# Attention by domain: products of a quarter array for T and the values, x loaded in two batches, gamma and beta once a block

**Trace summary.** One profiled execution on the slowest core, in us unless ns is written; L12 is line 12 of the kernel. 1 busy time (PEld: TensorE's weight loads), 2 busy tenths in 40 slices (PEclk: granted clock), 3 DMA queues, 4 the chain that ended last, 5 costly groups with the idle time before them and its releaser, 6 DMA issues.

```text
span 8421.7 us, 288439 instructions
## 1 busy us (share of the span) xinstructions
PE 8107.8 (96%) x91083; PEld 7204.0 (86%) x91083; DVE 6155.1 (73%) x10882; ACT 6153.4 (73%) x12245; POOL 6049.8 (72%) x6948
## 2 busy tenths in 40 slices
PE   6999999999999999999999999999999999999995
PEld 4888888888888888888888888888888888888884
DVE  5677777777777777777777777777777777777775
ACT  2777777777777777777777777777777777777773
POOL 1577777777777777777777777777777777777776
PEclk8999999999999999999999999999999999999997
DMA  1444444444444445444444444444444444444442
GB/s 46 109 132 134 132 133 132 134 132 135 131 135 130 134 132 135 131 134 132 133 133 132 133 132 132 132 133 132 134 131 134 132 134 132 133 132 134 132 126 78
DMA packets 1899855, 1080.88 MB, mean 128 GB/s; under 512 B 1600560, under 2 KB 1811896, under 8 KB 1899827
## 3 DMA queue, kind: packets, MB, share of 16 engines
q1 hardware_dynamic: 1783667, 639.34, 29.8%
q0 software_dynamic: 116160, 441.18, 18.0%
HBM read 238.21 MB, written 216.28 MB: 54 GB/s over the span
## 4 chain that ended last, share of the span: by engine, by line
PE 68%; DMA 12%; SPq 11%; issue 4%; ACT 3%; DVE 1%; POOL 1%; ACTq 0%; POOLq 0%; DVEq 0%
PE ps_t L731 15%; PE ps_s L773 12%; PE ps_y L742 11%; DMA a_sb<-a_tab 11%; PE ps_v L790 10%; PE ps_y L797 6%; PE ps_xt L754 5%; PE ps_pt L783 5%; SPq L275 5%; PE ps_bk L764 3%; SPq L282 3%; ACT xt L651 3%; SPq L264 2%; PE ps_y L695 0%; ACTq L651 0%
## 5 line engine op out<-in xcount | busy, mean ns | idle before, releaser
L356 POOL TENSOR_TENSOR e_sb<-e_sb,sm 100x500 f32<-100x500 f32 x1650 | 1850.2, 1121 | 1251.7 <-DVE sm L552 1243.4
L564 DVE TENSOR_REDUCE mx<-ps_s 100x10 f32<-100x500 f32 x1650 | 1115.2, 676 | 1538.4 <-PE ps_s L773 1426.0
L731 PE MATMUL ps_t<-xt,a_sb 128*128 (+1 forms) x6600 | 1695.2, 379 | 139.0 <-DMA a_sb<-a_tab 138.1
L773 PE MATMUL ps_s<-xbd,t_sb 128*100 128x100 f32 x16500 | 1777.9, 255 | 0.0
L790 PE MATMUL ps_v<-wv,xbd 128*100 128x64 f32 x16500 | 1678.8, 249 | 0.0
L773 PEld LDWEIGHTS ps_s<-xbd,t_sb 128*100 128x100 f32 x16500 | 1604.7, 168 | 37.6
L671 ACT ACTIVATE e_sb<-e_sb 100x500 f32<-100x500 f32 x1650 | 1022.6, 620 | 818.4 <-DVE e_sb L569 774.2
L790 PEld LDWEIGHTS ps_v<-wv,xbd 128*100 128x100 f32 x16500 | 1587.0, 168 | 0.0
L658 ACT ACTIVATE pt_sb<-ps_pt 100x500 f32<-100x500 f32 x1650 | 968.5, 587 | 818.7 <-PE ps_pt L783 735.1
L731 PEld LDWEIGHTS ps_t<-xt,a_sb 128*128 128x128 f32 x6600 | 1228.7, 190 | 387.6 <-issue 256.0
L742 PEld LDWEIGHTS ps_y<-pt_sb,vbd 100*64 100x64 f32 x33000 | 1095.5, 137 | 531.0 <-issue 529.8
(11 more groups left out here) (105 smaller groups left out, 9317.9 us busy)
## 6 DMA issues: line engine op xcount, KB each, us to landing
a_sb<-a_tab SPq DMA_DIRECT2D x1650, 128.0 KB, 2.1
xbd<-xt SPq DMA_DIRECT2D x3300, 62.5 KB, 2.2
yst<-yt SPq DMA_DIRECT2D x330, 625.0 KB, 4.0
xin<-in_x,x_idx POOLq DMA_INDIRECT x660, 3.9
out_y<-o_sb,o_idx POOLq DMA_INDIRECT x660
gb_sb<-gb_scratch,g_idx POOLq DMA_INDIRECT x330, 3.8
xt<-in_w_q SPq DMA_DIRECT2D x1, 128.0 KB, 3.0
g_tab<-gdom_scratch SPq DMA_DIRECT2D x5, 6.4 KB
```

The costliest lines, as they stand in the source:

```text
L356: nc.gpsimd.tensor_tensor(v, v, r, ALU.mult).then_inc(S["e_norm"], 1)
L564: nc.vector.tensor_reduce(out=mx[0:TOK, b, :], in_=sv, axis=AX_X, op=ALU.max).then_inc(S["max_done"], 1)
L731: last = nc.tensor.matmul(ps_t[:, h * HW_:(h + 1) * HW_], a_sb[:, u, h, :, :].rearrange("p s e -> p (s e)"), xt[:, pairs(c), :].rearrange( ...
L773: last = nc.tensor.matmul(ps_s[0:TOK, q * TOK:(q + 1) * TOK], t_sb[:, BUF3[b], q, :, :].rearrange("p h i -> p (h i)"), xbd[:, b, q, :, :]. ...
```

**Timings so far.**

| what | before |
|---|---|
| median of three runs | 8423.83 us (8422.12 to 8425.48) |
| profiled execution, span in its trace | 8423.83 us, 8421.7 us |
| TensorE busy (matmul) | 8107.8 us, 96% |
| VectorE, ScalarE, GpSimd busy | 6155.1 us, 6153.4 us, 6049.8 us (72 to 73%) |
| granted TensorE clock, mean | 0.989 of full speed |
| DMA, mean over the span | 128 GB/s |

**Computes.**

```python
B, F, E, H, D = 16384, 50, 64, 2, 8          # HD = 32
idx = domain_ids - 1
k = split_heads(inputs @ W_key); v = split_heads(inputs @ W_Value)
q = split_heads(einsum('bfe,beo->bfo', inputs, W_Query_domains[idx]))
attn = softmax(q @ k^T / sqrt(HD))           # 50 x 50 for each sample and head
out = relu(merge_heads(attn @ v) + inputs @ W_Res)
out = (out - mean) * rsqrt(var + 1e-6) * ln_scale[idx] + ln_bias[idx]
```

**Modification.** T and the values become products of 64x64 quarters of the array, with operands that start at partition 0 or 64 and outputs in partitions 0 or 64 on. For T the table of A loses its zeros (half its size), and a second, swapped copy `xsw` of x is loaded. Softmax rows get a pitch of 64 elements, so the transposes have 114 rows for 100 (`ROWS`). x is loaded for three and then for two chunks at a time, and gamma and beta once a block. The softmax transposes move to the head of a step with T behind them, the scores move ahead of the values, and ScalarE evicts in that order. The x transposes come in three lumps through one bank in place of two through two.

```diff
+ROWS = E + F
-XT_LUMPS = [(0, 5), (5, 5)]
+XT_LUMPS = [(0, 4), (4, 3), (7, 3)]
+X_LOADS = [(0, 3), (3, 5)]
+X_LOAD_OF = [0, 0, 0, 1, 1]
...
+def over_blocks(eng, windows, body):
+    for lo, hi, on in windows_to_spans(windows):
+        t = lo
+        while t < hi:
+            first = (t - 12) % ITS == 0 and "ln" in on
+            n = (hi - t) // ITS
+            if first and n > 1:
+                with eng.Fori(0, n) as i:
+                    for r in range(ITS):
+                        body(i * ITS + (t + r), on | {"block"} if r == 0 else on)
+                t += n * ITS
+            else:
+                body(t, on | {"block"} if first else on)
+                t += 1
...
-        a_tab = sb("a_tab", [P, D, H, 2, E])
+        a_tab = sb("a_tab", [P, D, H, E])
+        xsw = sb("xsw", [P, U, PC, F])
-        e_sb = sb("e_sb", [P, U, W])
+        e_sb = sb("e_sb", [P, U, 2 * PC, E])
...
@@ SyncE
+            def load_x(t, g):
+                lo, hi = X_LOADS[g]
+                p0 = chunk(t, lo) % (U * ITS * 2) * PC
+                for s in range(2):
+                    mine, other = slice(s * E, (s + 1) * E), slice((1 - s) * E, (2 - s) * E)
+                    px = bass.ds(p0, (hi - lo) * PC)
+                    sp.dma_start(xbd[mine, lo:hi, :, s, :].rearrange("p u q j -> p (u q) j"), xt[mine, px, :]
+                                 ).then_inc(xb_in[g], 16)
+                    sp.dma_start(xsw[mine, lo:hi, :, :].rearrange("p u q j -> p (u q) j"), xt[other, px, :]
+                                 ).then_inc(xb_in[g], 16)
...
-                        if u == 0 and "xt_on" in on:
-                            sp.wait_ge(S["xt_ev"], t * 2)
-                        ge(sp, S["s_mm"], c - 4)
-                        ge(sp, S["v_mm"], c - 4)
-                        for s in range(2):
-                            r = slice(s * E, (s + 1) * E)
-                            sp.dma_start(xbd[r, u, :, s, :], xt[r, pairs(c), :]).then_inc(xbd_in[u], 16)
-                    if u == 0 and "bk" in on:
+                    if "front" in on and u == 1:
+                        sp.wait_ge(S["xt_ev"], t // ITS * (ITS * 3))
+                        sp.sem_inc(S["sp_go"], 1)
+                        ge(sp, S["v_mm"], (t - 5) * U - 2)
+                        load_x(t, 0)
+                    if u == 3 and "bk" in on:
...
+                    if "front" in on and u == 4:
+                        ge(sp, S["v_mm"], (t - 5) * U)
+                        load_x(t, 1)
...
@@ ScalarE
+            def x_out(t, g, on):
+                f0, nf = XT_LUMPS[g]
+                act.wait_ge(S["xt_mm"], t * 3 + g + 1)
...
+                nc.scalar.activation(
+                    xt[:, bass.ds(t // ITS % 2 * NP, NP), bass.ds(t % ITS * FI + f0, nf)],
+                    ps_xt[:, 0:nf * NP].rearrange("p (f q) -> p q f", f=nf), ACT.Copy).then_inc(S["xt_ev"], 1)
...
+                    if "xt" in on and u == 3:
+                        x_out(t, 0, on)
+                    if "xt" in on and u == 4:
+                        x_out(t, 2, on)
+                    if "xt" in on and u == 3:
+                        x_out(t, 1, on)
...
                         for s in range(2):
+                            r = slice(s * E, s * E + F)
                             last = nc.scalar.activation(
-                                vbd[0:TOK, b, :, :, s, :],
-                                ps_v[0:TOK, 0:PC * E].rearrange("p (q h d) -> p q h d", q=PC, h=H),
-                                ACT.Copy, scale=vmask[0:TOK, s:s + 1])
+                                vbd[r, b, :, :, s, :],
+                                ps_v[r, 0:PC * E].rearrange("p (q h d) -> p q h d", q=PC, h=H), ACT.Copy)
...
@@ TensorE
+            def x_turn(t, g):
+                f0, nf = XT_LUMPS[g]
+                ge(pe, S["xt_ev"], t * 3 + g)
+                for f in range(nf):
+                    last = nc.tensor.transpose(ps_xt[:, f * NP:(f + 1) * NP],
+                                               xint[0:NP, f0 + f, :, :].rearrange("p s e -> p (s e)"),
+                                               ident[0:NP, 0:NP])
+                last.then_inc(S["xt_mm"], 1)
...
                         pe.wait_ge(a_in[u], (t - 4) * 16)
+                        pe.wait_ge(xb_in[X_LOAD_OF[u]], (t - 4) * 64)
                         ge(pe, S["t_ev"], c)
-                        for h in range(H):
-                            last = nc.tensor.matmul(ps_t[:, h * HW_:(h + 1) * HW_],
-                                                    a_sb[:, u, h, :, :].rearrange("p s e -> p (s e)"),
-                                                    xt[:, pairs(c), :].rearrange("p q f -> p (q f)"),
-                                                    start=True, stop=True)
...
+                    if lagged(on, u, 3):
+                        c, b = chunk(t, u, 3), (u - 3) % U
+                        pe.wait_ge(S["e_norm"], c + 1)
+                        ge(pe, S["pt_ev"], c)
+                        e = e_sb[0:TOK, b, :, :].rearrange("p g j -> p (g j)")
+                        for q in range(PC):
+                            last = nc.tensor.transpose(
+                                ps_pt[0:ROWS, q * TOK:(q + 1) * TOK], e[:, q * 2 * E:q * 2 * E + ROWS],
+                                ident[0:TOK, 0:TOK])
+                        last.then_inc(S["pt_mm"], 1)
+                    if "front" in on:
+                        for r, e in ((0, 0), (1, 1), (0, 1), (1, 0)):
+                            k = slice(r * E, (r + 1) * E)
+                            xs = xbd[k, u, :, e, :] if r == e else xsw[k, u, :, :]
+                            last = nc.tensor.matmul(ps_t2[e * E:(e + 1) * E, r, 0:HW_], a_sb[k, u, r ^ e, :], xs,
+                                                    start=True, stop=True)
                         last.then_inc(S["t_mm"], 1)
...
+                        for q in range(PC):
+                            for s in range(2):
+                                k = slice(s * E, (s + 1) * E)
+                                last = nc.tensor.matmul(ps_v[s * E:s * E + F, q * E:(q + 1) * E],
+                                                        xbd[k, b, q, s, :], wv[k, :], start=True, stop=True)
+                        last.then_inc(S["v_mm"], 1)
...
-                        for q in range(PC):
-                            last = nc.tensor.matmul(ps_v[0:TOK, q * E:(q + 1) * E],
-                                                    xbd[:, b, q, :, :].rearrange("p s j -> p (s j)"), wv[:, :],
-                                                    start=True, stop=True)
-                        last.then_inc(S["v_mm"], 1)
...
+                        if u == 3 and "xt_on" in on:
+                            pe.wait_ge(S["xt_ev"], t * 3)
...
+                    if "xt" in on and u == 2:
+                        pe.wait_ge(S["xc_done"], t + 1)
+                        x_turn(t, 0)
+                    if "xt" in on and u == 3:
+                        x_turn(t, 2)
```

More of the change, by code:

```diff
@@ L104, in sem @@
             return ctx.enter_context(nc.semaphore(name))
-        ps_t, ps_s, ps_pt, ps_v, ps_y, ps_bk = (
+        ps_s, ps_pt, ps_v, ps_y, ps_bk, ps_xt = (
             ctx.enter_context(nc.psum_tensor(n, [P, 512], F32))
-            for n in ("ps_t", "ps_s", "ps_pt", "ps_v", "ps_y", "ps_bk"))
-        ps_xt = ctx.enter_context(nc.psum_tensor("ps_xt", [P, 2, 512], F32))
-        a_banks = [(ps_xt[:, 0, :], ps_xt[:, 1, :]), (ps_y, ps_bk)]
+            for n in ("ps_s", "ps_pt", "ps_v", "ps_y", "ps_bk", "ps_xt"))
+        ps_t2 = ctx.enter_context(nc.psum_tensor("ps_t2", [P, 2, 512], F32))
+        ps_t = ps_t2[:, 0, :]
+        a_banks = [(ps_t2[:, 1, :], ps_xt), (ps_y, ps_bk)]
         ident = sb("ident", [P, P])
@@ L126, in build @@
         xbd = sb("xbd", [P, U, PC, 2, F])
-        a_sb = sb("a_sb", [P, U, H, 2, E])
+        xsw = sb("xsw", [P, U, PC, F])
+        a_sb = sb("a_sb", [P, U, H, E])
         t_sb = sb("t_sb", [P, 3, PC, H, F])
-        e_sb = sb("e_sb", [P, U, W])
-        gdom = e_sb[P - 1:P, :, :].rearrange("p u w -> p (u w)")[:, 0:NG].bitcast(I32)
+        e_sb = sb("e_sb", [P, U, 2 * PC, E])
+        gdom = e_sb[P - 1:P, :, :, :].rearrange("p u g j -> p (u g j)")[:, 0:NG].bitcast(I32)
         pt_sb = sb("pt_sb", [P, 3, W])
@@ L198, in build @@
         gdom_f = xtf[0:1, o0:o0 + NG].bitcast(I32)
-        assert TOK < P and NG <= U * W and o0 + NG <= F * RING
+        assert ROWS < P and NG <= U * 2 * PC * E and o0 + NG <= F * RING
         names = """ids_in w_in wk_in_s wvr_in gb_in_s gb_done gdom_in samp oh_done perm_mm pool_c
@@ L210, in build @@
         a_in = [sem(f"a_in{b}") for b in range(U)]
-        xbd_in = [sem(f"xbd_in{b}") for b in range(U)]
+        xb_in = [sem(f"xb_in{g}") for g in range(len(X_LOADS))]
         block = ctx.enter_context(nc.Block())
@@ L236, in _ @@
             for s in range(2):
-                sp.dma_start(wv[s * E:(s + 1) * E, :], w_v).then_inc(S["wvr_in"], 16)
```

(144 more changed lines are left out.)

20 lines of the change are left out of this document (10 added, 10 removed).

**Outcome.** The changed kernel took 9941.73 us (median of four runs, 9933.25 to 9944.52) against 8423.64 us for the kernel before in the same comparison: 1.18 times as long, 95% interval 1.178 to 1.1821. The forecast was 8,370 us.

What follows compares the result with a forecast made beforehand. TensorE, busy 96% of the span, was taken as the bound; terms -430 +250 +60 -139 +230 +60 gave about +30 us, and leaning slightly to faster the forecast was 8,370 us, range 7,850 to 8,750.

Steps and rivals of the forecast that it cites:

- The new wait of T: T reading the loaded copy of x: first batch late once a block (66 times), 3 to 4 us open, about 230 us.
- T becomes slower: T on TensorE, as eight quadrant passes: 1.05 to 1.15 us for 0.94, costing about 0.15 us a chunk, 250 us.
- The values save 0.26 us a chunk: Values on TensorE, as 20 quarter products: 0.6 us for 0.86, saving 0.26 us a chunk, 430 us.
- The longer softmax rows: Softmax transposes on TensorE load 114 columns for 100: their 980.5 us grow by perhaps 60 us.
- The wait for the domain's table goes: T's wait for its table row, 139.0 us, should go because the big y load now stands behind other work.
- The x transposes' wait on their one bank: Smaller waits on TensorE of the x transposes for their one bank: 60 us added.
- quarters that might overlap better than assumed: Quadrants on TensorE overlapping better than assumed would push the sum of about +30 us well down; lean slightly to faster.
- Slower, the other side: Slower, chance 0.41; strongest way: quadrant passes hardly overlap, T takes 1.5 us or more, time about 9,200 us.

**Why the prediction was wrong.**

The main cause: after the change T, which heads each chunk's work on TensorE, needs the loaded copies of x, and the copies for the first three chunks of an iteration came about 3 us late in every iteration. TensorE stood idle there for 1200.5 us, nearly all of it in 329 waits, and behind them it ran some microseconds at half clock. With T taken from the transposed x again, and the order, the batches and the quarter products of the values as changed, the idle time there was 4.5 us and the kernel took 8418.61 us in place of 9941.73 us, the time of the kernel before (8416.41 us in that comparison).

- **The new wait of T stands open only once a block, 3 to 4 us, 230 us in all: the step that failed.** The head of a block was read right as a late place: 5.5 us of idle time there, some 360 us in all. But the other four iterations, which the sum put at nothing, wait about 3.1 us each, and the whole came to 1200.5 us. The sum took 4.5 us for the load and took it that outside the heads it leaves early enough. In the trace the batch can't leave before the values of its third chunk (4025.8 us), SyncE needs 2.8 us to get from the first of its four loads to the last, and each lands 5.4 to 5.5 us after its issue (median; 62.5 KB took 2.2 us before). That is some 8 us, and TensorE has about 6 us of other work till then. Loads of one chunk each, which leave four steps ahead, took the wait away outside the heads of blocks, and the time fell from 9941.73 to 8721.28 us.
- **The clock wasn't in the sum at all.** The forecast counted a wait as its length. Behind a wait of 3.15 us the trace shows 7.10 us at a mean clock of 0.53, T at 1.04 us and the scores at 1.93 us where 0.58 and 1.06 are the times at full clock. With products that nobody reads put into the wait the mean clock went from 0.900 to 0.974 and the time down by 597 us, though TensorE still started the first step when the loads had landed. An estimate from other rows: an undisturbed iteration of 23.64 us (measured with loads of one chunk each) and 3.64 us of wait (1200.5 over 330) make 27.3 us; the blocks of the changed kernel follow each other every 146 to 150 us, about 29.5 us an iteration. The 2.2 us between, some 730 us in all, are put down to the slow clock. The Trainium skill's page TensorE: Matmul & The Clock Gate, section "HAM oscillation — how this bites in real kernels", tells of a kernel whose clock falls in a DMA wait before every tile; this trace agrees, with a clock of 0.52 to 0.76 in the 7.1 us behind each of thirteen waits in a row.
- **T becomes slower, 1.05 to 1.15 us a chunk: wrong, with the sign.** T fell from 0.94 to 0.58 us at full clock, 594 us over 1,650 chunks; some 0.1 us a chunk of it goes to the transposes ahead, which took 0.53 us from start to start before quarter products and 0.43 us before full ones. The forecast let only neighbouring passes overlap. Eight passes of 250 columns in 0.58 us are 72 ns a pass, against 235 ns for a pass of the full array, as if more than three ran at a time. The Trainium skill's page TensorE: Matmul & The Clock Gate, section "The mechanism", says that products in different tiles of the array overlap; the 0.58 us agrees for quarters in fp32.
- **The values save 0.26 us a chunk: too much.** They fell from 0.86 to 0.69 us, 280 us over all chunks, where 430 us were forecast. The scores, now between the attention products and the values, took 1.06 us, where before the change they took 0.96 us behind the attention products and 0.88 us behind other transposes. That gave back 165 us or more. With full T the kernel was no faster than before, although it had the quarter products of the values: they paid for little more than the rest of the change. The longer softmax rows, put at 60 us, cost nothing there: ahead of full products the five transposes took 0.43 us with 114 rows as with 100.
- **The wait for the domain's table goes:** right. T waited 138.1 us for it before; in the trace after no such wait is left. The x transposes' wait on their one bank was put at 60 us and measured 136.2 us.
- **The sum and the forecast.** The terms came to about +30 us, some 8,455 us. The 8,370 us took 85 us more off for quarters that might overlap better than assumed, and no row had priced that.
- **Slower, the other side:** it was given 0.41, but its strongest way there was a mechanism (quarters that hardly overlap, T at 1.5 us or more) that the trace refutes.

A rival that the profile suggests fell too. 109 of the 329 waits, 347.0 us, are put down to GpSimd's normalization. By the program the transposes of the first step need a normalization that had ended 4.5 us earlier (in the wait that ends at 4005.14 us); the one that the profile names serves the next step and only happened to end last. With T taken from the transposed x, in the same order of steps, 1.6 us of such waits were left.

What stays open: whether the quarter products can be kept without the wait. With loads of one chunk an undisturbed iteration took 23.64 us for 24.78 us, 376 us over 330 iterations. But the heads of blocks still waited 2.9 us, and mostly behind them the load of the outputs came late, since SyncE's issues took 23.5 to 24.0 us an iteration and left it nothing to catch up with. A double buffer for the copies wasn't tried, nor x transposed earlier for the heads of blocks.

**What to carry to other kernels.**

A faster product that needs one more operand is judged by when that operand can be there: add up the release of its buffer, the issue of every load in the batch and the landing of the last, and hold the sum against the work that the engine has left till then, in an ordinary iteration as well as at the edges. A batch leaves with its last buffer's release and lands with its last load, so it saves issues and costs lead. On TensorE a repeated wait of some microseconds is to be counted with the slow stretch behind it, here by the estimate above 2.2 us for 3.6 us of wait.

**What the runs showed of the hardware that was not expected.**

- Four quarters of the array ran fp32 products nearly side by side: eight passes of 250 columns in 0.58 us, where four full passes took 0.94 us.
- Ahead of quarter products the group before took longer from start to start: the five softmax transposes took 0.43 us before full products and 0.53 us before quarter products; ten score passes took 0.88 to 0.96 us before transposes and 1.06 us before quarter products. Why isn't shown.
- Four loads of 187.5 KB issued within 3 us landed 5.4 to 5.5 us after their issues in the median, the 62.5 KB ones 2.1 to 2.2 us. In the chain shown SyncE took 0.56 to 1.33 us for an issue.
- Two short waits in a block cost more than their length: with loads of one chunk each, waits of 2.14 and 2.98 us stood in a block that took 128.2 us, where five undisturbed iterations make 118.2 us.
